# Output rows shifted by one against the sample tile, and the y difference moved to GpSimd

## The edit

The output rows of a step are now one further down than its samples. The upper half of a pair's matmuls reads `samp` itself; the lower half reads `samp_low`, the samples shifted by two rows, which is half a tile, so two copies fill it (three when the ring of three slots wraps round). The first row of each image has no step of its own: it is made by three matmuls from `samp_top` in the fourth step of the image, with a result and a store of its own, and the last step of an image stores one row fewer. The residual is read from the ring's plane one row down. GpSimd makes the y difference right behind its addition, where VectorE made it a step later. The fills of GpSimd at the edges of an image, and the waits, follow from this. The part left out renames semaphores, widens `lay_row` to several quadrants, and moves the edge fills.

```diff
--- before.py
+++ after.py
@@ -60,9 +60,9 @@
     def image(t, b):
         return t[bass.ds(b, 1), :, :, :].rearrange("b c h w -> (b c) h w")
 
-    def own_rows(t, b, row0):
-
-        return image(t, b)[:, bass.ds(row0, G, QR), :]
+    def own_rows(t, b, row0, n):
+
+        return image(t, b)[:, bass.ds(row0, n, QR), :]
 
     def image_rows(b, row, n):
 
@@ -92,9 +92,12 @@
         near = sb("near", [P, NT, 3, G, WP])
         shift = sb("shift", [P, NT, 2, G, WP])
         samp = sb("samp", [P, NU, G, WP])
-        samp_up = sb("samp_up", [P, NU, G, WP])
-        samp_dn = sb("samp_dn", [P, NU, G, WP])
+
+        samp_low = sb("samp_low", [P, NU, G, WP])
+
+        samp_top = sb("samp_top", [P, WP])
         res = sb("res", [P, NO, G, W])
+        res_top = sb("res_top", [C, W])
         stat_in = sb("stat_in", [P, NS, CH])
         stat_out = sb("stat_out", [P, CH])
         chunk_sum = sb("chunk_sum", [P, NS])
...
@@ -276,55 +286,60 @@
                 load(bb, row, (u + AHEAD) % NX, over and row == 0, s == STEPS - 1 - AHEAD)
                 if not (fresh and s < LAG):
                     before = s is not None and s < LAG
-                    store(n - LAG, b - 1 if before else b, (STEPS + s - LAG if before else m - LAG) * SR, u - LAG)
+                    store(n - LAG, b - 1 if before else b, (STEPS + s - LAG if before else m - LAG) * SR, u - LAG,
+                          s == LAG, s == LAG - 1)
 
                 hold(sp, "sp", samp_done, n + 1 + CREDIT)
                 hold(sp, "sp", out_mm, n - LAG + 1 + CREDIT)
-                a, z = u % NU, (u - 1) % NU
-                if s != 0:
-                    sp.dma_start(samp_dn[P - C:P, z, G - 1], samp[0:C, a, 0]).then_inc(dn_last[z], 16)
-                sp.dma_start(samp_up[C:P, a], samp[0:P - C, a]).then_inc(moved[a], 16)
-                sp.dma_start(samp_up[0:C, a, 1:G], samp[P - C:P, a, 0:G - 1]).then_inc(moved[a], 16)
-
+                a = u % NU
+                if a != 0:
+                    in_order = samp_low.rearrange("p n g w -> p (n g) w")
+                    sp.dma_start(in_order[HALF:P, a * G - 1:a * G + G - 1], samp[0:HALF, a]).then_inc(next_low[a], 16)
+                else:
+                    if s == 0:
+                        sp.sem_inc(next_low[a], 16)
+                    else:
+                        sp.dma_start(samp_low[HALF:P, NU - 1, G - 1], samp[0:HALF, a, 0]).then_inc(next_low[a], 16)
+                    sp.dma_start(samp_low[HALF:P, a, 0:G - 1], samp[0:HALF, a, 1:G]).then_inc(next_low[a], 16)
+                sp.dma_start(samp_low[0:HALF, a], samp[HALF:P, a]).then_inc(own_low[a], 16)
                 if s == 0:
-                    sp.wait_ge(fills, b * FILLS + ROW_ABOVE)
-                above = beyond[0:C, :] if s == 0 else samp[P - C:P, z, G - 1]
-                sp.dma_start(samp_up[0:C, a, 0], above).then_inc(moved[a], 16)
-                sp.dma_start(samp_dn[0:P - C, a], samp[C:P, a]).then_inc(moved[a], 16)
-                sp.dma_start(samp_dn[P - C:P, a, 0:G - 1], samp[0:C, a, 1:G]).then_inc(moved[a], 16)
+                    sp.dma_start(samp_top[C:P], samp[0:P - C, a, 0]).then_inc(top_in, 16)
                 if s == STEPS - 1:
-                    sp.wait_ge(fills, b * FILLS + SAMPLES_BELOW)
-                    sp.dma_start(samp_dn[P - C:P, a, G - 1], beyond[P - C:P, :]).then_inc(dn_last[a], 16)
-
-
-            def store(n, b, row0, u):
+                    hold(sp, "sp", fills, b * FILLS + SAMPLES_BELOW)
+                    sp.dma_start(samp_low[HALF:P, a, G - 1], beyond[HALF:P, :]).then_inc(below_in, 16)
+
+
+            def store(n, b, row0, u, first, last):
 
                 hold(sp, "sp", out_done, n + 1 + CREDIT)
                 for r in range(QR):
-                    sp.dma_start(own_rows(out, b, row0 + r), res[r * C:(r + 1) * C, u % NO]).then_inc(stored[u % NO], 16)
+                    rows = G - 1 if last and r == QR - 1 else G
+                    sp.dma_start(own_rows(out, b, row0 + r + 1, rows),
+                                 res[r * C:(r + 1) * C, u % NO, 0:rows]).then_inc(stored[u % NO], 16)
+                if first:
+                    hold(sp, "sp", top_done, b + 1)
+                    sp.dma_start(own_rows(out, b, 0, 1), res_top.rearrange("p (g w) -> p g w", g=1)).then_inc(top_stored, 16)
 
 
             for k in range(NU):
-                sp.sem_inc(moved[k], MOVED)
-                sp.sem_inc(dn_last[k], LAST)
+                sp.sem_inc(own_low[k], OWN_LOW)
+                sp.sem_inc(next_low[k], NEXT_LOW[k])
             for k in range(NO):
                 sp.sem_inc(stored[k], STORED)
             images(sp, step)
             for late in range(LAG):
                 s = STEPS - LAG + late
-                store((B - 1) * STEPS + s, B - 1, s * SR, s)
+                store((B - 1) * STEPS + s, B - 1, s * SR, s, False, late == LAG - 1)
 
             for k in range(2):
                 sp.wait_ge(stored[k], (B * STEPS // 2 + 1) * STORED)
+            sp.wait_ge(top_stored, B * 16)
             for k in range(AHEAD):
                 sp.wait_ge(rows_in[k], (B * STEPS // AHEAD + 1) * ROWS_IN)
 
 
         @block.gpsimd
         def _(pool):
-
-            for t in (samp_up, samp_dn, samp):
-                nc.gpsimd.memset(t[:], 0.0).then_inc(tiles_ready, 1)
 
             for t in (near, shift):
                 nc.gpsimd.memset(t[:], 0.0).then_inc(pads_ready, 1)
...
@@ -374,47 +390,51 @@
                 pool.wait_ge(v_xprod, n + 1)
                 base, pair = flat(ring[:, a, UP:MID + 1]), flat(near[:, t, 0:2])
                 nc.gpsimd.tensor_tensor(pair, base, pair, ALU.add).then_inc(v_xlerp, 1)
+                pool.wait_ge(v_xlerp, n + 1)
+                nc.gpsimd.tensor_tensor(line(near[:, t, 0]), line(near[:, t, 0]), line(near[:, t, 1]),
+                                        ALU.subtract).then_inc(v_ydiff, 1)
...
@@ -586,12 +606,26 @@
                     pe.wait_ge(picked[k], n + CREDIT)
                     conv(p_off[k], k, ring[:, a, UP], ring[:, a, DOWN]).then_inc(off_mm[k], 1)
 
-            def output(b, i, u):
+            def output(b, i, u, last):
                 n, a = b * STEPS + i * U + u, u % NU
-                pe.wait_ge(moved[a], (uses(b, i, u, NU) + 1) * MOVED)
-                pe.wait_ge(dn_last[a], (uses(b, i, u, NU) + 1) * LAST)
+                pe.wait_ge(own_low[a], (uses(b, i, u, NU) + 1) * OWN_LOW)
+                pe.wait_ge(next_low[a], (uses(b, i, u, NU) + 1) * NEXT_LOW[a])
+                if last is not None:
+                    pe.wait_ge(below_in, last * 16)
+                else:
+                    pe.wait_ge(next_low[(a + 1) % NU], (uses(b, i, u + 1, NU) + 1) * NEXT_LOW[(a + 1) % NU])
                 pe.wait_ge(out_done, n + CREDIT)
-                conv(p_out, OUTC, samp_up[:, a], samp_dn[:, a]).then_inc(out_mm, 1)
+                conv(p_out, OUTC, samp[:, a], samp_low[:, a]).then_inc(out_mm, 1)
+
+            def first_row(b, fresh):
+                pe.wait_ge(top_in, (b + 1) * 16)
+                pe.wait_ge(fills, b * FILLS + ROW_ABOVE)
+                if not fresh:
+                    pe.wait_ge(top_done, b)
+                for dx in range(KW):
+                    mm = nc.tensor.matmul(p_top[0:HALF, 0:W], wt[:, OUTC, dx, :], samp_top[:, dx:dx + W],
+                                          start=(dx == 0), stop=(dx == KW - 1))
+                mm.then_inc(top_mm, 1)
 
             offset_means(1)
             output_mean(1)
...
@@ -686,20 +722,20 @@
                 dve.wait_ge(out_mm, n + 1 + CREDIT)
                 dve.wait_ge(stored[u % NO], (uses(b, i, u - 2, NO) + 1) * STORED)
                 nc.vector.scalar_tensor_tensor(res[:, u % NO], p_out[:, :, 0:W], bias[:, 2:3],
-                                               ring[:, u % NX, MID, :, 1:W + 1],
+                                               ring[:, u % NX, DOWN, :, 1:W + 1],
                                                ALU.add, ALU.add).then_inc(out_done, 1)
 
-            dve.wait_ge(tiles_ready, 3)
-
-
-
-
-            def y_diff(n, u):
-
-                t = u % NT
-                dve.wait_ge(v_xlerp, n + 1)
-                nc.vector.tensor_tensor(line(near[:, t, 0]), line(near[:, t, 0]), line(near[:, t, 1]),
-                                        ALU.subtract).then_inc(v_ydiff, 1)
+            def first_result(b, fresh):
+
+                dve.wait_ge(top_mm, b + 1)
+                if not fresh:
+                    dve.wait_ge(top_stored, b * 16)
+                nc.vector.scalar_tensor_tensor(res_top[:, :], p_top[0:C, 0:W], bias[0:C, 2:3], ring[0:C, 0, MID, 0, 1:W + 1],
+                                               ALU.add, ALU.add).then_inc(top_done, 1)
+
+
+
+
 
             def y_prod(n, u):
                 t = u % NT
@@ -712,9 +748,7 @@
                 t, z = u % NT, u % NU
 
 
-                dve.wait_ge(moved[z], (uses(b, i, u - 3, NU) + 1) * MOVED)
```

(56 more changed lines are left out.)

## The program it belongs to

```python
# x: (8, 32, 384, 384) float32
v = group_norm(x, 16 groups)                     # no scale, no shift
off = (sigmoid(conv3x3(v, w_off, b_off)) - 0.5) * 2   # 64 channels: an x and a y shift per channel and pixel
offx, offy = off.reshape(n, 2, h, w)[:, 0] / (w - 1), [:, 1] / (h - 1)
ix = reflect((gx_base - offx + 1) * 0.5 * (w - 1), w - 1)
iy = reflect((gy_base - offy + 1) * 0.5 * (h - 1), h - 1)
sampled = bilinear(v, ix, iy)                    # shifts stay under one pixel
out = x + conv3x3(sampled, w_dcn, b_dcn)         # 32 channels, padding 1
```

## Baseline

| what | before |
|---|---|
| median of three runs | 4825.73 us (4825.3 to 4831.91) |
| profiled execution, its time | 4814.81 us |
| profiled execution, its span | 4812.7 us |
| mean granted TensorE clock | 0.986 of full speed |
| busy share: TensorE, VectorE, ScalarE, GpSimd | 95%, 94%, 73%, 30% |
| chain that ended last: TensorE, SyncE's queue, issue, VectorE | 57%, 17%, 13%, 5% |
| moved by DMA, and the mean rate | 1084.88 MB, 225 GB/s |

### Its profile

One profiled execution on the slowest core, in us unless ns is written; L12 is line 12 of the kernel. 1 busy time (PEld: TensorE's weight loads), 2 busy tenths in 40 slices (PEclk: granted clock), 3 DMA queues, 4 the chain that ended last, 5 costly groups with the idle time before them and its releaser, 6 DMA issues.

```text
span 4812.7 us, 94838 instructions
## 1 busy us (share of the span) xinstructions
PE 4568.1 (95%) x27996; PEld 2124.6 (44%) x27996; DVE 4509.8 (94%) x3628; ACT 3510.1 (73%) x4638; POOL 1451.4 (30%) x491
## 2 busy tenths in 40 slices
PE   4999999999999999999999999999999999999998
PEld 2444444444444444444444444444444444444444
DVE  7999999999999999999999999999999999999997
ACT  7788767776677766777667776677766777677774
POOL 2223332223322232222332223222233222332223
PEclk9999999999999999999999999999999999999999
DMA  7999889888798888888888888889878888788887
GB/s 241 241 250 247 231 205 239 233 237 211 203 238 230 232 211 210 235 230 235 206 211 233 231 229 208 214 229 242 231 201 215 233 236 234 191 226 231 234 235 188
DMA packets 678175, 1084.88 MB, mean 225 GB/s; under 512 B 118208, under 2 KB 562592, under 8 KB 677792
## 3 DMA queue, kind: packets, MB, share of 16 engines
q1 hardware_dynamic: 636320, 929.92, 75.7%
q10 hardware_dynamic: 41472, 151.01, 9.9%
HBM read 625.91 MB, written 150.99 MB: 161 GB/s over the span
## 4 chain that ended last, share of the span: by engine, by line
PE 57%; SPq 17%; issue 13%; DVE 5%; DMA 3%; ACT 2%; POOL 1%; DVEq 0%; POOLq 0%
PE p_off L557 37%; PE p_out L557 20%; SPq L243 7%; DMA samp_dn<-samp 3%; SPq L304 3%; DVE near L742 1%; SPq L292 1%; SPq L294 1%; SPq L287 1%; SPq L293 1%; SPq L286 1%; ACT shift L503 1%; DVE samp L719 1%; ACT p_off L508 1%; SPq L285 1%
## 5 line engine op out<-in xcount | busy, mean ns | idle before, releaser
L557 PE MATMUL p_off<-ring,wt 128*64 128x384 f32 x18432 | 3062.0, 488 | 29.2 <-issue 24.0
L376 POOL TENSOR_TENSOR near<-ring,near 128x1544 f32<-128x1544 f32 x384 | 1339.0, 3487 | 3282.2 <-DVE near L756 3281.7
L557 PEld LDWEIGHTS p_off<-ring,wt 128*64 128x64 f32 x18432 | 1403.3, 137 | 1612.6 <-issue 1456.6
L557 PE MATMUL p_out<-samp_up,wt 128*64 128x384 f32 x4608 | 1596.6, 497 | 142.2 <-DMA samp_dn<-samp 120.1
L557 PE MATMUL p_out<-samp_dn,wt 128*64 128x384 f32 x4608 | 1598.4, 497 | 0.0
L503 ACT ACTIVATE shift<-p_off,bias 128x768 f32<-128x768 f32 x768 | 688.1, 896 | 1140.2 <-PE p_off L557 1135.7
L732 DVE COPY_PREDICATED near<-p_off,ring 128x2292 f32<-128x2292 uint32 x384 | 1063.4, 2769 | 213.2 <-ACT p_off L508 196.8
L557 PEld LDWEIGHTS p_out<-samp_up,wt 128*64 128x64 f32 x4608 | 628.0, 139 | 986.4 <-issue 896.7
L432 ACT ACTIVATE near<-ring 128x2304 f32<-128x2304 f32 x385 | 814.4, 2115 | 1.1 <-DVEq L678 1.1
L508 ACT ACTIVATE p_off<-p_off,bias 128x768 f32<-128x768 f32 x768 | 672.2, 875 | 24.9
L751 DVE TENSOR_TENSOR near<-near,ring 128x1544 f32<-128x1544 f32 x384 | 679.8, 1770 | 0.1
(11 more groups left out here) (47 smaller groups left out, 545.7 us busy)
## 6 DMA issues: line engine op xcount, KB each, us to landing
ring<-in_x SPq DMA_DIRECT2D x3079, 144.0 KB, 3.3
out<-res SPq DMA_DIRECT2D x1536, 96.0 KB, 3.6
stat_in<-in_x ACTq DMA_DIRECT2D x288, 512.0 KB, 4.9
samp_up<-samp SPq DMA_DIRECT2D x384, 289.5 KB, 3.0
samp_dn<-samp SPq DMA_DIRECT2D x384, 289.5 KB, 3.0
samp_up<-samp SPq DMA_DIRECT2D x760, 48.2 KB, 2.8
samp_dn<-samp SPq DMA_DIRECT2D x760, 48.2 KB, 3.1
ring<-in_x SPq DMA_DIRECT2D x36, 512.0 KB, 4.8
```

The costliest lines, as they stand in the source:

```text
L376: nc.gpsimd.tensor_tensor(pair, base, pair, ALU.add).then_inc(v_xlerp, 1)
L557: mm = nc.tensor.matmul(dst[half * HALF:(half + 1) * HALF, g, 0:W], wt[:, conv_no, dx, :], src[:, g, dx:dx + W], start=(dx == 0), stop=(dx ...
```

## On the chip

The kernel now needs 3.3% less time.

The changed kernel takes 4669.72 us (median of four runs, 4666.99 to 4674.62) against 4825.51 us: a ratio of 0.9674, 95% interval 0.9662 to 0.9686, or 156 us less. The profiled execution took 4666.99 us with a span of 4663.4 us, and its mean granted TensorE clock is 0.994 of full speed, where it was 0.986.

The account below looks back on a forecast made before the run. TensorE was taken to bound the kernel, with rounds staying at 11.63 us; 120 + 45 us and some following delays, 165 to 200 us, would go. Forecast 4645 us, 8 times in 10 between 4600 and 4725 us.

Parts of the forecast that it names:

- rounds of 11.63 us on TensorE: TensorE's offset-convolution and output matmuls fill each round without a gap; 384 rounds of 11.63 us make 4466 of 4812.7 us.
- hold-ups at a loop's end: On SyncE's queue, busy 11.1 of 11.6 us a round, one hold-up was to make sample copies late and TensorE wait.
- late for many rounds: After one hold-up SyncE's nearly full queue was to stay late for many rounds, with TensorE waiting for the copy.
- the prediction's 11.1 us: SyncE's round of eight loads, four stores and six sample copies, read as lasting from 2609.79 to 2620.88 us.
- A round of about 9 us: SyncE's queue after losing three or four of six issues of about 0.6 us each, so that it can catch up.
- VectorE's lost subtraction: VectorE, as full as TensorE and without slack, was to lose the 0.95 us subtraction from its round.
- GpSimd's subtraction, estimated at 1.75 us: Half its 3.49 us addition; ends about 5.5 us after the x product, VectorE needing it about 5.9 us after.
- The rival, a round 1 us longer: Two-row copy or GpSimd subtraction 1 us late each round: 384 us more, about 5020 us; slower had chance 0.06.
- 120 us of waits: TensorE's waits for sample copies, 120.1 us on the page before, were all to go.
- 45 us of clock: Output matmuls averaging 497 instead of 486 ns from low clock after idling: about 45 us over 4608 pairs, to go.

## Afterwards

### Why the prediction was right in its time and only in part in its cause

The main cause of the measured gain: in the kernel before, SyncE, whose queue issues every load and store and the sample copies, lost 2.6 to 3.6 us at the jump back of its loop, once in six steps in seven of eight images, and its queue was too full to make that up before TensorE needed the copies. The change took away both conditions. It shortened SyncE's program, so that the loop of images 1 to 7 came to lie where the jump takes 0.3 us; and it cut the issues. Either alone brings most of the gain. With 60 idle semaphore increments put ahead of the loops and nothing else changed, the old kernel took 4677.73 us (ratio 0.9689, 3.1% less). With the change's loops pushed back to a bad place by 92 increments, the changed kernel took 4704.61 us (ratio 0.9738, 2.6% less). The change itself measured 0.9674. So the change is worth 2.6% where both kernels have the gap in those images, and about half a per cent where neither has it at all (0.9641 with every loop of the changed kernel placed well, against 0.9689). That its loops came to lie well was luck: nothing in the change aimed at it.

- **That rounds of 11.63 us on TensorE bound the flow:** right. The median step is 11.62 us before and after, and in all the kernels run but the one whose copies were cut into more issues.
- **That the stalls come from SyncE's queue, by hold-ups at a loop's end:** right as to the place. What failed is the next step: the prediction took the hold-up as given, and had the shorter queue catch up with it. In images 1 to 7 of the changed kernel there was nothing left to catch up with: the time from the loop's branch to the next instruction had fallen from about 3 us to 0.3 us. In image 0, where the change brought the gap in (3.6 to 3.7 us), five rounds still stalled, 16 us in all.
- **That the hold-up makes the queue late for many rounds:** right for the queue, wrong for TensorE. In the loops of images 1 to 7 of the kernel before, the queue started the copies 0.3 us behind the stores, which is without waiting for samples, in 120 of the 210 steps that lie behind a jump. Two of its rounds without a wait took 11.34 and 11.45 us from load to load, so it could win back only 0.2 to 0.3 us in each; the prediction's 11.1 us left out the time between the last copy and the next load. But TensorE's loss sits mostly in one step of each six, and most of the other steps run near 11.62 us.
- **That fewer issues relieve the queue:** right. A round of about 9 us was forecast; one with three copies took 8.5 us without its wait. It is what makes the gap cheap where it is present. With the change's two or three copies and its loops in a bad place, the queue waited for samples again in the second round behind the gap, and the stall was 1.6 us on average, against 3.9 us with six copies. When the change's copies were cut into as many issues as before, at the same bytes, the time was 4961.73 us; so the halved copies (1084.88 to 932.95 MB moved in all) do not by themselves absorb the gap. What they are worth beside fewer issues, no run shows.
- **That VectorE's lost subtraction helps:** the prediction made much of a VectorE without slack and gave the move no number; it was worth nothing. Moved alone, 4834.59 against 4832.49 us; undone alone in the changed kernel, 4666.08 us. TensorE paces the steps, and a VectorE that just fits is no worse here than one with a microsecond to spare.
- **That GpSimd's subtraction, estimated at 1.75 us, ends in time:** right, 1.84 us, and 6.3 us of waiting in the whole span. The rival, a round 1 us longer, did not come; added to 4645 us, its 384 us would be 5029 us and not the 5020 us stated.
- **The sum, 120 us of waits and 45 us of clock, 165 to 200 us in all:** somewhat large; 156 us were measured (4825.51 to 4669.72). Of the waits for copies 94 us went; 26.5 of 120.1 us stayed, image 0's among them. TensorE's busy time fell by 40 us, 4568.1 to 4527.7 us, near the 45 us for the clock, but the working of that term does not hold: 11 ns on 4608 matmuls would be 51 us, and matmuls of 487 to 497 ns overlap (24 take 3.87 us), so their number times their length is not time of the engine. The first row of each image was counted as nothing. The step in which it is made exceeds 11.62 us by 2.3 us in images 1 to 7, where that step of the kernel before has 0.1 to 0.8 us: some 13 us more in all. With image 0's loop placed well too, the time is 4649.06 us, close to the predicted 4645, with the gaps gone, which the prediction did not foresee.

The Trainium skill, "Runtime: NRT & Kernel Launch", section "Instruction fetch mechanics", says that most engines hold two blocks of 256 instructions, and that a taken branch to a target outside that window waits for a fetch by DMA. By that page, as an estimate, such a loop fits where it touches two blocks and not where it touches three. The trace agrees in that the gap comes and goes with the place and with the fetched packets. It also agrees in the count: with SyncE's instructions numbered along its program, one and the same division into blocks of 256 puts all ten loops with a short jump in the eight kernels into two blocks each, and all six with a long jump into three. No run here shows the blocks themselves, or where they begin.

### What to carry to other kernels

Before a gain is put down to the work that a change removes, look where the time per round went: a loss once in each round of a hardware loop points to the jump, and idle instructions ahead of the loop, which move it without changing any work, test that in one run. A change that adds or removes instructions on a queue moves every loop behind it, and may win or lose by that alone: here 3.1% with a full queue, and 1.0% with the relieved one (0.9738 against 0.9641). A queue that is full in every round turns each gap into a stall of the engine it feeds (3.9 us here, against 1.6 us with slack), so slack there is worth having even if no gap is seen now.

### What the runs showed of the hardware that was not expected

- The jump back of a loop of 273 to 302 instructions on SyncE took 0.25 to 0.4 us in some places of the program and 2.5 to 3.8 us in others, with all the work the same. The outer jump, at a change of image, took 2.4 to 3.0 us on SyncE in all eight kernels.
- A gap of 3 us on a queue that computes nothing cost TensorE up to 6 us, since after its wait the next 24 matmuls began at half the full clock: 7.05 instead of 3.87 us, at a granted clock of 0.50 behind 3.1 us of idle time.
- Copies of 12 or 13 partitions took SyncE 0.80 us each where five followed one another (4.02 us), those of 16 partitions 0.62 us where four did (2.50 us), and one of 64 partitions 0.59 us.
